# A fused cross-attention kernel: seven normalisations moved to ScalarE, the output product split in two parts, and a second range of natural keys loaded instead of turned

## The chip, the cores and the metric

The kernel runs on the 8 cores of one Trainium2 chip, one launch, no communication between cores. Each core takes 4 of the 32 batch rows. The metric is the device time in microseconds of the slowest core. The times of the kernel before are 114.84, 113.66 and 114.55 us, with the median 114.55 us.

## The reference

What is computed, for x of 32 x 56 x 256, a context of 32 x 1500 x 128 and a mask over the 1500 keys:

```python
# layer 0: one head, gate, rms norm
memory_proj = memory @ W_mem.T
attn = softmax(hidden_states @ memory_proj.T / sqrt(256))
memory_context = attn @ memory_proj
gate = sigmoid(concat([hidden_states, memory_context]) @ W_gate.T + b_gate)
x = rmsnorm(hidden_states + gate * memory_context, norm_w)

# layer 1: 16 heads of 64, masked; then feed-forward
q = layernorm(x, ln_q_g, ln_q_b) @ Wq * 64 ** -0.5
k, v = split(media @ Wkv)                      # media is the same context
attn = softmax(where(media_mask, q @ k.T, -big))
x = x + tanh(attn_gate) * ((attn @ v) @ Wo)
h = layernorm(x, ln_ff_g, ln_ff_b)
x = x + tanh(ff_gate) * (gelu(h @ W1) @ W2)
```

## The kernel before

A core has two halves of two batch rows each (h = 0, 1), padded to 64 rows per batch row, so that a half fills 128 partitions. Every engine has its program written out by hand, in one fixed order; the engines meet by semaphores only. An engine takes its instructions in order, so a wait holds all that stands behind it.

**Layer 0.** For each half the scores against the turned context (`scores0`) come in three key ranges of 500 keys. VectorE takes the maxima (`maxima0`), ScalarE the exponentials (`exp0`), TensorE turns the probabilities (`probs0_T`), ScalarE or VectorE copies them back (`probs0_in`), and `contexts0` multiplies them with the context in natural order (keys on the partitions). For half 0 the natural keys of ranges 0 and 1 are made from the turned ones: TensorE turns them (`context_T(c, j)`, four transposes of 125 x 128 each), and ScalarE or VectorE copies them out (`context_in`). Range 2 is loaded (`load_natural`, 512 KB). `gate_rows`, `gate_bias`, `gate_z` and `gate_m` make the gate, and then come the row statistics and the normalised rows (`rows1`). A flag over the mask (`any_attended`, `find_general`, `any_general`, `general_in`) chooses between a usual path, which looks at the last 375 keys only, and a general one. With these inputs the usual one, `fast()`, runs.

**Layer 1.** The weights of the keys are drawn into the queries (`queries1`, `absorb`), so that the scores go against the context itself. There are 28 score tiles of 128 rows and 375 keys, 7 for each batch row. A tile n goes through `score_tile` (TensorE, three products of reduced fp32 parts, hi and lo), `masked` (VectorE), `exp_tile` (ScalarE, with the row sum), `reciprocal` and `normalise` (VectorE), `probs_T` (TensorE, three transposes), `probs_hi` (ScalarE) and `probs_lo` (VectorE). `attend(u)` multiplies groups of 3, 2 and 2 tiles with the context's parts; `outputs_in(u)` (ScalarE) empties the one bank of `attend`, and `attend(u + 1)` waits for it. `values(h, k)` applies the value weights, `values_in` copies them to the tile `vT`, and `attention_out(h, part)` multiplies with `wo` in plain fp32, 8 products of 256 columns for each half. Then follow `residual`, `hat2`, `rows2`, `hidden` and `feed_forward_out`; the last works with two parts of each operand (`second_hi`, `second_lo`, `hidden_hi`, `hidden_lo`), three products for each one.

**Parts of the context.** ScalarE rounds the last 375 keys (`context_hi` for the turned ones, `values_hi` for the natural ones), and GpSimd makes the rest that is left over (`context_lo`, tile `cT_lo`; `values_lo`, tile `cn_lo`). GpSimd also makes the mask's bias (`mask_bias`), powers of -0.5 (`row_scale`, `norm_scale`, `stats2`) and paddings.

**Loads.** SyncE issues all loads from one queue, in this order: x and W_mem, the mask's rows, three ranges of half 0, the natural keys, two gate weights, the bias, half 1's ranges with the rows and Wq between them, the key weights, the mask's tail, the natural context of half 1, the value weights. Three large loads of 1 MB wait:

```python
            sp.wait_ge(pe_s0[1], 3)
            sp.wait_ge(p_cT, HALVES)
            load(w2, w2_in_d, w2_in)

            sp.wait_ge(pe_c0[1], 3)
            load(wo[:, :, :], wo_in_d, wo_in)
```

`w2` goes into the place of half 1's turned context, so it waits for both `context_lo` (`p_cT`); `wo` goes into the place of the half 1 probabilities, and is issued behind `w2`. `w1` waits for the last `queries1`.

Of the kernel before, what the change touches and what calls it, by code (L numbers as in the profile page):

```python
# [11 lines left out]
def xattn_kernel(nc, xt_wmem, gate_w, gate_x, rows, bias_row, ctxt_in, nat_in_d, ctx_in, mask, mask_tail, wq_in_d, wkt_in_d, wv_in_d, wo_in_d, w1_in_d,  # L12
# [28 lines left out]
    RING = 8  # L41
    WARM = 9
# [4 lines left out]
    with ExitStack() as stack:  # L47
# [8 lines left out]
        def sem(name):  # L56
# [76 lines left out]

        ident = sb("ident", [128, 128])
        first = sb("first", [128, 128])
# [10 lines left out]
        one4 = sb("one4", [NB, 1])  # L146
# [13 lines left out]
        flags = sb("flags", [NB, 1])  # L160
# [6 lines left out]
        NATB = ((3, 4), (5, 7))  # L167
# [22 lines left out]
        pe_nat, nat_T = [[[sem(f"{n}{c}{j}") for j in range(J)] for c in range(2)] for n in ("pe_nat", "nat_T")]  # L190
# [21 lines left out]
            sem(n) for n in ("v_u2", "p_r3", "v_hat2", "pe_hatT2", "v_ffT", "a_ffT")]  # L212
        pe_h, a_gelu, pe_y, v_out = [sem(n) for n in ("pe_h", "a_gelu", "pe_y", "v_out")]
        a_hhi, v_hlo, a_w2hi, v_w2lo = [sem(n) for n in ("a_hhi", "v_hlo", "a_w2hi", "v_w2lo")]
        p_hpad = sem("p_hpad")
# [34 lines left out]
        def _(sp):  # L250
# [9 lines left out]
            def load_natural():  # L260
                load(ctx0[:, 2].rearrange("p j t e -> p (j t e)"), nat_in_d, nat_in)
# [16 lines left out]
            load_ctxT(1, 1)  # L278
            load_wq(0)
            load_ctxT(1, 2)  # L280
# [21 lines left out]
        def _(pool):  # L302
# [78 lines left out]
            values_lo(0)  # L381
            stats(0)
            row_scale(0)
            norm_scale(0)
            mask_bias(0)
            context_lo(0)
            context_lo(1)
            mask_bias(1)
            mask_bias(2)
            general = is_general(nc.gpsimd)  # L390
            with pool.If(general == 0):
                values_lo(1)
                mask_bias(3)
                stats(1)
                norm_scale(1)
                row_scale(1)
                stats2(0)
                hidden_pads(pe_o, len(GROUPS))
                stats2(1)
            with pool.Else():  # L400
# [3 lines left out]
                general_inputs()  # L404
                hidden_pads(a_o, TILES)
# [3 lines left out]
        def _(act):  # L409
# [103 lines left out]

            def probs_hi(n):
# [224 lines left out]
        def _(dve):  # L739
# [227 lines left out]
            def general_path():  # L967
# [20 lines left out]
                for k in range(4):  # L988
                    second_lo(k)
# [743 lines left out]
```

## Time and profile before

| | |
|---|---|
| median of 3 runs | 114.55 us (113.66 to 114.84) |
| profiled execution, its own time | 114.25 us |
| its span (first to last instruction, slowest core) | 112.4 us; the 8 cores 111.0 to 112.4 us |
| granted TensorE clock of the cores | 0.995 to 1.000 |
| TensorE busy | 105.7 us (94%) |
| VectorE busy | 73.9 us (66%) |
| ScalarE busy | 64.0 us (57%) |
| GpSimd busy | 20.2 us (18%) |
| loaded from HBM | 12.06 MB |

The span is the profiled time less what lies around it, here 1.85 us. Busy time of TensorE is modelled: its matmuls overlap, so a single one's duration is longer than the distance from one start to the next. That distance (the pitch) is what an added or removed matmul costs while TensorE never stops. The clock was at the upper of its two levels (2.4 GHz) through the whole span.

### The profile page before, as it was taken

How to read it: one execution, taken by the hardware profiler on the slowest of the kernel's cores; microseconds unless marked ns; L12 is line 12 of the kernel's file. 1: busy time of each engine (PE TensorE's matmuls, PEld its weight loads, DVE VectorE, ACT ScalarE, POOL GpSimd, SP SyncE). 2: the span in 40 equal slices, each digit the busy share in tenths (PEclk: the TensorE clock that was granted, in tenths of full speed). 3: DMA queues.
4: the chain of work that ended last, by engine and by line, in shares of the span. 5: the costliest groups of instructions: out<-in, count | busy, mean ns of one | idle time of the engine just before them, and what ended most of it. 6: DMA issues, size and time to landing. Idle time of an engine off the chain costs nothing.

```text
span 112.4 us, 2408 instructions; the slowest of 8 cores (111.0 to 112.4 us)
## 1 busy us (share of the span) xinstructions
PE 105.7 (94%) x838; PEld 93.9 (83%) x838; DVE 73.9 (66%) x222; ACT 64.0 (57%) x162; POOL 20.2 (18%) x32
## 2 busy tenths in 40 slices
PE   6947999999999999999999999999999999999980
PEld 6945578645998888998999998999999988999970
DVE  0073677287059999997669688898996555751610
ACT  5001652115889757595876689698887675155400
POOL 5000006032913996023000000000000030200000
PEclk9999999999999999999999999999999999999999
DMA  3898999999700086500007300000000000000011
GB/s 89 220 288 296 332 287 339 320 347 343 288 35 6 0 289 242 222 0 0 0 0 248 131 0 3 0 6 0 0 0 3 0 6 0 0 3 6 3 55 50
DMA packets 3338, 12.52 MB, mean 111 GB/s; under 512 B 373, under 2 KB 762, under 8 KB 2938
## 3 DMA queue, kind: packets, MB, share of 16 engines
q1 hardware_dynamic: 3322, 12.32, 32.9%
q8 instruction: 8, 0.13, 0.5%
q14 instruction: 8, 0.07, 0.2%
HBM read 12.06 MB, written 0.26 MB: 110 GB/s over the span
## 4 chain that ended last, share of the span: by engine, by line
PE 88%; DMA 7%; issue 1%; SPq 1%; DVE 0%; ACT 0%; ACTq 0%
PE ps L1357 9%; PE ps L1316 7%; DMA ctxT<-in_ctxt 7%; PE ps L1414 6%; PE ps L1398 6%; PE ps L1265 5%; PE ps L1344 5%; PE ps L1237 5%; PE ps L1372 5%; PE ps L1374 4%; PE ps L1373 4%; PE ps L1346 4%; PE ps L1345 4%; PE ps L1330 4%; PE ps L1388 3%; PE ps L1244 3%
## 5 line engine op out<-in xcount | busy, mean ns | idle before, releaser
L511 ACT ACTIVATE ctxT<-ctxT,cmin 128x375 f32<-128x375 f32 x28 | 16.9, 606 | 3.4 <-DVE cmin L888 3.3
L905 DVE TENSOR_TENSOR pT_lo<-ps,pT_hi 125x384 fp32r<-125x384 f32 x28 | 14.6, 550 | 4.6 <-ACT pT_hi L520 4.4
L888 DVE CUSTOM_DVE_ANT_0 ctxT<-ps,mbias 128x375 f32<-128x375 f32 x28 | 14.9, 542 | 2.1 <-issue 1.6
L520 ACT ACTIVATE pT_hi<-ps 125x384 fp32r<-125x384 f32 x28 | 12.8, 491 | 3.7 <-PE ps L1357 3.7
L1357 PE MATMUL ps<-ident,ctxT 128*125 128x128 f32 x84 | 12.1, 276 | 0.0
L1357 PEld LDWEIGHTS ps<-ident,ctxT 128*125 128x125 f32 x84 | 11.2, 187 | 0.4
L1372 PE MATMUL ps<-pT_hi,cn_hi 125*128 125x256 f32 (+1 forms) x36 | 11.5, 319 | 0.1
L899 DVE TENSOR_SCALAR ctxT<-ctxT,rsum 128x375 f32<-128x375 f32 x28 | 11.3, 430 | 0.0
L1344 PE MATMUL ps<-cT_hi,q_hi 128*128 128x376 f32 x28 | 10.8, 386 | 0.0
L1374 PE MATMUL ps<-pT_hi,cn_lo 125*128 125x256 f32 (+1 forms) x36 | 10.8, 300 | 0.0
L1373 PE MATMUL ps<-pT_lo,cn_hi 125*128 125x256 f32 (+1 forms) x36 | 10.8, 300 | 0.0
L357 POOL TENSOR_TENSOR small<-small,neg_half 128x1 f32<-128x1 f32 x2 | 1.5, 740 | 45.1 <-DVE small L917 45.1
L1346 PE MATMUL ps<-cT_hi,q_lo 128*128 128x376 f32 x28 | 9.3, 334 | 0.0
L1345 PE MATMUL ps<-cT_lo,q_hi 128*128 128x376 f32 x28 | 9.3, 333 | 0.0
L1316 PEld LDWEIGHTS ps<-lnT,wq 128*128 128x128 f32 x64 | 7.4, 192 | 0.7 <-issue 0.6
L1316 PE MATMUL ps<-lnT,wq 128*128 128x112 f32 x64 | 7.7, 276 | 0.3 <-ACT lnT L487 0.3
L1237 PE MATMUL ps<-ctxT,q0T 128*64 128x500 f32 x24 | 5.9, 598 | 2.0 <-DMA ctxT<-in_ctxt 2.0
L1398 PE MATMUL ps<-wo,vT 128*128 128x256 f32 x32 | 7.7, 379 | 0.0
L525 ACT ACTIVATE oT<-ps 128x256 f32<-128x256 f32 (+1 forms) x12 | 5.0, 419 | 4.5 <-PE ps L1374 4.3
L1414 PE MATMUL ps<-ffT,wq 128*128 128x112 f32 x64 | 7.4, 274 | 0.0
L1414 PEld LDWEIGHTS ps<-ffT,wq 128*128 128x128 f32 x64 | 7.4, 192 | 0.1
L1372 PEld LDWEIGHTS ps<-pT_hi,cn_hi 125*128 125x128 f32 x36 | 6.8, 189 | 0.5 <-issue 0.5
(138 smaller groups left out, 224.2 us busy)
## 6 DMA issues: line engine op xcount, KB each, us to landing
ctxT<-in_ctxt SPq DMA_DIRECT2D x6, 500.0 KB, 10.1
ctx<-in_ctx SPq DMA_DIRECT2D x2, 768.0 KB, 18.9
wq<-in_wq SPq DMA_DIRECT2D x2, 512.0 KB, 15.0
ctxT<-in_w SPq DMA_DIRECT2D x1, 1024.0 KB, 6.0
wo<-in_wo SPq DMA_DIRECT2D x1, 1024.0 KB, 5.9
wq<-in_w SPq DMA_DIRECT2D x1, 1024.0 KB, 6.1
ctx<-in_nat SPq DMA_DIRECT2D x1, 512.0 KB, 10.4
wkT<-in_wkt SPq DMA_DIRECT2D x1, 512.0 KB, 17.8
```

The source lines that it names most:

```text
L511: nc.scalar.activation(v, v, ACT.Exp, bias=cmin[:, n:n + 1], scale=-1.0, accum_out=sums[:, n:n + 1]).then_inc(a_exp, 1)
L888: v.tensor_tensor_reduce(out=sc[:, n % RING, :], in0=ps[:, SB[n % 2], ODD:ODD + CH], in1=mbias[:, b, :], scale=-1.0, scalar=-NEG, op0=ALU. ...
L905: v.tensor_tensor(pT_lo[0:KP, u % 2, :, cols], transposed(n), pT_hi[0:KP, u % 2, :, cols].bitcast(fp32), ALU.subtract).then_inc(v_pT, 1)
L1316: ins = mm(ps[:, QB[h][k], i * T:(i + 1) * T], wq[:, k, t, i * 128:(i + 1) * 128], lnT[:, t, :], start=(t == 0), stop=(t == DT - 1))
L1344: mm(bank, q_hi[:, b, cols], cT_hi[:, b, :], start=True, stop=False)
L1345: mm(bank, q_hi[:, b, cols], cT_lo[:, b, :], start=False, stop=False)
L1357: ins = tr(ps[0:KP, TBANK + n % TB, t * 128:(t + 1) * 128], sc[:, n % RING, t * KP:(t + 1) * KP], ident[:, :])
L1372: mm(ps[:, OB, 0:w], cn_hi[0:KP, b, t, :], hi, start=(t == 0), stop=False)
L1373: mm(ps[:, OB, 0:w], cn_hi[0:KP, b, t, :], lo, start=False, stop=False)
L1374: ins = mm(ps[:, OB, 0:w], cn_lo[0:KP, b, t, :], hi, start=False, stop=(t == KT - 1))
L1398: ins = mm(ps[:, ATTB[h], 0:D], vT[:, h, j].rearrange("p j s -> p (j s)"), wo[:, j, :], start=(j == 0), stop=(j == HP - 1))
L1414: ins = mm(ps[:, W1B[h][k], i * T:(i + 1) * T], w1[:, t, f * 128:(f + 1) * 128], ffT[:, t, :], start=(t == 0), stop=(t == DT - 1))
```

## The change

1. `ACT_NORMS = (3, 7, 11, 17, 20, 23, 25)`: the normalisation of these 7 of 28 tiles is done by ScalarE. The 28 reciprocals of one column become 14 of two columns (`reciprocals`), so a pair waits for both of its exponentials.
2. `attention_out` works with two parts of each operand: `output_hi` (ScalarE, 4 pieces of 128 x 512) and `output_lo` (VectorE, 4 pieces) split `wo`; `values_in` now writes the rounded part and `values_lo` (VectorE, 4 pieces of 128 x 448) the rest. It has three products where it had one, 48 in all in place of 16. Its first part for half 0 comes later in the order.
3. The gate's bias goes in two rounded parts (`bias_hi`, `bias_lo`); the load of the bias waits for nothing now.
4. `context_T` and `context_in` remain for range 0 only. Ranges 1 and 2 of the natural keys of half 0 are one load of 1 MB in the place of the one of 512 KB.
5. All engines' orders are written anew: `context_lo(0)` comes first on GpSimd, `values_hi(0)` and with it `values_lo(0)` come later; half 1's third range is loaded ahead of Wq; `normalise`, `output_hi`, `output_lo`, `second_hi`, `second_lo` stand between the other steps.

The core of the diff:

```diff
+    ACT_NORMS = (3, 7, 11, 17, 20, 23, 25)
...
             def load_natural():
-                load(ctx0[:, 2].rearrange("p j t e -> p (j t e)"), nat_in_d, nat_in)
+                load(ctx0[:, 1:3].rearrange("p c j t e -> p (c j t e)"), nat_in_d, nat_in)
...
-            sp.wait_ge(p_step, 3)
-            load(bgate[0:1, :], bias_row, bias_in)
+            load(bgate[:, :], bias_row, bias_in)
...
+            def value_pads(scored, count):
+                pool.wait_ge(scored, count)
+                g.memset(v_parts[:, :, :, :, S:SP].bitcast(fp32), 0.0).then_inc(p_vpad, 1)
...
+            def bias_hi():
+                act.wait_ge(bias_in, 16)
+                act.wait_ge(p_bg, 1)
+                nc.scalar.activation(bg_hi[0:1, :], bgate[:, :], ACT.Copy).then_inc(a_bghi, 1)
...
+            def normalise(n):
+                act.wait_ge(v_rs, n // 2 + 1)
+                nc.scalar.activation(sc[:, n % RING, :], sc[:, n % RING, :], ACT.Copy,
+                                     scale=rsum[:, n:n + 1]).then_inc(a_prob, 1)
...
+            def output_hi(k):
+                act.wait_ge(wo_in, 16)
+                nc.scalar.activation(wo_hi[:, 2 * k:2 * k + 2, :], wo[:, 2 * k:2 * k + 2, :],
+                                     ACT.Copy).then_inc(a_wohi, 1)
...
-            def reciprocal(n):
-                dve.wait_ge(a_exp, n + 1)
-                v.reciprocal(rsum[:, n:n + 1], sums[:, n:n + 1]).then_inc(v_rs, 1)
+            def reciprocals(m):
+                dve.wait_ge(a_exp, 2 * m + 2)
+                v.reciprocal(rsum[:, 2 * m:2 * m + 2], sums[:, 2 * m:2 * m + 2]).then_inc(v_rs, 1)
...
+            def values_lo(h, k):
+                dve.wait_ge(a_v, HALVES * h + k + 1)
+                v.tensor_tensor(v_lo[h][:, 4 * k:4 * k + 4, :, 0:S],
+                                ps[:, VB[h][k], 0:4 * T].rearrange("p (k j s) -> p k j s", k=4, j=J),
+                                v_hi[h][:, 4 * k:4 * k + 4, :, 0:S].bitcast(fp32), ALU.subtract).then_inc(v_vlo, 1)
+
+            def output_lo(k):
+                part = slice(2 * k, 2 * k + 2)
+                dve.wait_ge(a_wohi, k + 1)
+                v.tensor_tensor(wo_lo[:, part, :], wo[:, part, :], wo_hi[:, part, :].bitcast(fp32),
+                                ALU.subtract).then_inc(v_wolo, 1)
...
             def gate_bias(h):
-                pe.wait_ge(bias_in, 16)
+                pe.wait_ge(v_bglo, 1)
                 pe.wait_ge(p_const, 2)
-                ins = mm(ps[:, 7, 0:D], first[:, :], bgate[:, :], start=False, stop=(h == 1))
+                mm(ps[:, 7, 0:D], first[:, :], bg_hi[:, :], start=False, stop=False)
+                ins = mm(ps[:, 7, 0:D], first[:, :], bg_lo, start=False, stop=(h == 1))
...
                 for j in range(2 * part, 2 * part + 2):
-                    ins = mm(ps[:, ATTB[h], 0:D], vT[:, h, j].rearrange("p j s -> p (j s)"), wo[:, j, :],
-                             start=(j == 0), stop=(j == HP - 1))
+                    hi, lo = [part[h][:, j].rearrange("p j s -> p (j s)") for part in (v_hi, v_lo)]
+                    mm(ps[:, ATTB[h], 0:D], hi, wo_hi[:, j, :], start=(j == 0), stop=False)
+                    mm(ps[:, ATTB[h], 0:D], hi, wo_lo[:, j, :], start=False, stop=False)
+                    ins = mm(ps[:, ATTB[h], 0:D], lo, wo_hi[:, j, :], start=False, stop=(j == HP - 1))
```

**GpSimd, from the first rest of the context to the branch.** `cn_lo<-ctx0` is `values_lo(0)`, `cT_lo` is `context_lo`, `mbias` is `mask_bias`, `small` are the row statistics. Before:

```order
L328 TENSOR_TENSOR cn_lo<-ctx0,cn_hi 125x768 [waits v_v3,a_cn]
L344 TENSOR_SCALAR small<-ssq 128x1 [waits a_ssq]
L345 TENSOR_SCALAR small<-ssq 128x1
L349 TENSOR_TENSOR small<-small,neg_half 128x1 [waits v_u]
L353 TENSOR_TENSOR small<-small,neg_half 128x1 [waits p_v]
L333 TENSOR_SCALAR mbias<-mask_u8 128x375 [waits mask_in]
L320 TENSOR_TENSOR cT_lo<-ctxT,cT_hi 128x752 [waits a_cT] x2
L333 TENSOR_SCALAR mbias<-mask_u8 128x375 [waits mask_in] x2
```

The same stretch in the changed kernel:

```order
L330 TENSOR_TENSOR cT_lo<-ctxT,cT_hi 128x752 [waits a_cT]
L358 TENSOR_SCALAR small<-ssq 128x1 [waits a_ssq]
L359 TENSOR_SCALAR small<-ssq 128x1
L363 TENSOR_TENSOR small<-small,neg_half 128x1 [waits v_u]
L343 TENSOR_SCALAR mbias<-mask_u8 128x375 [waits mask_in]
L338 TENSOR_TENSOR cn_lo<-ctx0,cn_hi 125x768 [waits v_v3,a_cn]
L367 TENSOR_TENSOR small<-small,neg_half 128x1 [waits p_v]
L343 TENSOR_SCALAR mbias<-mask_u8 128x375 [waits mask_in] x2
L330 TENSOR_TENSOR cT_lo<-ctxT,cT_hi 128x752 [waits a_cT]
```

The second `cT_lo`, which releases the load of `w2` and with it that of `wo`, now stands behind `values_lo(0)`, `norm_scale(0)` and two more `mask_bias`.

**ScalarE, layer 1, from `outputs_in(0)` on.** `oT` is `outputs_in`, `pT_hi` is `probs_hi` (tiles 5 and 6 here), `sq_junk` is `squares(1)`, `ctxT,sums` is `exp_tile`. Before:

```order
L525 ACTIVATE oT<-ps 128x384 [waits pe_o]
L520 ACTIVATE pT_hi<-ps 125x3x128 [waits pe_o,pe_pT] x2
L481 ACTIVATE x1<-x1,small 128x256 [waits v_hat,p_rstd]
L475 ACTIVATE sq_junk,ssq<-ya 128x256 [waits v_fused]
L525 ACTIVATE oT<-ps 128x256 [waits pe_o]
L511 ACTIVATE ctxT,sums<-ctxT,cmin 128x375 [waits v_s] x2
```

The same stretch in the changed kernel:

```order
L551 ACTIVATE oT<-ps 128x384 [waits pe_o]
L546 ACTIVATE pT_hi<-ps 125x3x128 [waits pe_o,pe_pT] x2
L576 ACTIVATE wo_hi<-wo 128x512 [waits wo_in]
L496 ACTIVATE sq_junk,ssq<-ya 128x256 [waits v_fused]
L551 ACTIVATE oT<-ps 128x256 [waits pe_o]
L502 ACTIVATE x1<-x1,small 128x256 [waits v_hat,p_rstd]
L480 ACTIVATE gates<-rows3 128x2 [waits rows_in]
L532 ACTIVATE ctxT,sums<-ctxT,cmin 128x375 [waits v_s] x2
```

A wait for the load of `wo` (`output_hi(0)`) now stands ahead of `squares(1)` and of `outputs_in(1)`, for which `attend(2)` waits.

**ScalarE, from the last copy of half 0's queries to the branch.** `q_hi` is `queries_hi`, `cn_hi` is `values_hi(0)`, `cT_hi` is `context_hi(1)`, `p0Tb` is `probs0_in(1, 1)`. Before, `values_hi(0)` came ahead of the gate's copies, and here stood:

```order
L506 ACTIVATE q_hi<-ps 128x4x2x56 [waits pe_a] x4
L450 ACTIVATE p0Tb<-ps 125x512 [waits pe_p0T1]
L417 ACTIVATE cT_hi<-ctxT 128x752 [waits ctxT_in12]
```

Now:

```order
L527 ACTIVATE q_hi<-ps 128x4x2x56 [waits pe_a] x4
L442 ACTIVATE cn_hi<-ctx0 125x768 [waits nat_in]
L433 ACTIVATE cT_hi<-ctxT 128x752 [waits ctxT_in12]
L466 ACTIVATE p0Tb<-ps 125x512 [waits pe_p0T1]
```

`values_hi(0)` has moved from ahead of the gate to behind `queries_hi(0, 1, 1)`, and `probs0_in(1, 1)` behind two copies.

## Rows read from the trace of the kernel before

**Rows 1.** The page: busy time of the engines, and the chain that ended last.
```profile
PE 105.7 (94%) x838; PEld 93.9 (83%) x838; DVE 73.9 (66%) x222; ACT 64.0 (57%) x162; POOL 20.2 (18%) x32
...
PE 88%; DMA 7%; issue 1%; SPq 1%; DVE 0%; ACT 0%; ACTq 0%
```

**Rows 2.** Waits of TensorE: who waited for whom, total us, times, longest.
```profile
PE ps L1237 <- DMA ctxT<-in_ctxt: 2.0, 1, 2.0
PE ps L1195 <- DVE yd L1146: 1.1, 1, 1.1
PE ps L1316 <- ACT lnT L487: 0.3, 1, 0.3
```

**Rows 3.** Chain of waits in order of time: start us, us, engine, line, count.
```profile
13.38 0.44 PE ps L1225 x4
...
16.31 0.87 PE ps L1218 x4
...
92.56 3.46 PE ps L1398 x16
```

**Rows 4.** Timeline of TensorE, second and last of 42 matmuls of `feed_forward_out`: start us, us.
```profile
104.26 0.28 PE L1427 MATMUL ps<-rest_r,h_hi 128*128 128x256 f32 x1
...
108.96 0.28 PE L1428 MATMUL ps<-late,h_lo 128*128 128x256 f32 x1
```

**Rows 5.** DMA issues in a short window each: KB each, us from issue to landing.
```profile
pack<-in_gate_w SPq DMA_DIRECT2D x1, 256.0 KB, 11.0
...
ctxT<-in_w SPq DMA_DIRECT2D x1, 1024.0 KB, 6.0
```

**Rows 6.** Timeline of SyncE's queue: start us and us of the issue.
```profile
3.42 0.84 SPq L252 DMA_DIRECT2D pack<-in_gate_w  x1
...
37.32 0.33 SPq L252 DMA_DIRECT2D ctxT<-in_w  x1
```

**Rows 7.** Windows: us, busy of each engine, granted clock, DMA share, GB/s.
```profile
18.00:20.00 2.00, 2.00 (x31) 1.77 (x28) 1.40 (x4) 0.00 (x0) 1.57 (x1) 1.00 1.02 347
...
41.50:42.00 0.50, 0.50 (x5) 0.50 (x4) 0.50 (x3) 0.00 (x0) 0.50 (x1) 1.00 1.09 459
...
65.00:92.00 27.00, 27.00 (x226) 25.79 (x224) 22.21 (x77) 21.11 (x58) 1.06 (x3) 1.00 0.01 2
```

**Rows 8.** Timeline of GpSimd: start us, us, operation, count, idle before.
```profile
17.73 1.83 POOL L328 TENSOR_TENSOR cn_lo<-ctx,cn_hi 125x768 fp32r<-125x768 f32 x1 [15.39 <-DVE v L801]
...
25.25 0.60 POOL L353 TENSOR_TENSOR small<-small,neg_half 128x1 f32<-128x1 f32 x1
...
35.43 1.80 POOL L320 TENSOR_TENSOR cT_lo<-ctxT,cT_hi 128x752 fp32r<-128x752 f32 x1 [4.13 <-ACT cT_hi L417]
37.31 3.08 POOL L333 TENSOR_SCALAR mbias<-mask_u 128x375 f32<-128x375 uint8 x2
```

**Rows 9.** Timeline of ScalarE.
```profile
32.50 1.43 ACT L506 ACTIVATE q_hi<-ps 128x448 fp32r<-128x448 f32 x3
...
35.25 0.83 ACT L426 ACTIVATE cn_hi<-ctx 125x768 fp32r<-125x768 f32 x1
...
49.03 0.43 ACT L475 ACTIVATE sq_junk<-ya 128x256 f32<-128x256 f32 x1
...
49.54 0.39 ACT L525 ACTIVATE oT<-ps 128x256 f32<-128x256 f32 x1
```

**Rows 10.** Timeline of TensorE at the first product of `attend(2)`.
```profile
50.31 0.28 PE L1372 MATMUL ps<-pT_hi,cn_hi 125*128 125x256 f32 x1
```

**Rows 11.** Lines: shapes, count, busy us, mean ns, idle before.
```profile
L511 ACT ACTIVATE ctxT<-ctxT,cmin 128x375 f32<-128x375 f32 x28 | 16.9, 606 | 3.4 <-DVE cmin L888 3.3
...
L899 DVE TENSOR_SCALAR ctxT<-ctxT,rsum 128x375 f32<-128x375 f32 x28 | 11.3, 430 | 0.0
...
L552 ACT ACTIVATE late<-ctxT 128x512 fp32r<-128x512 f32 x4 | 2.5, 626 | 0.0
```

**Rows 12.** Timeline of VectorE, `hat2(0)`.
```profile
91.52 0.55 DVE L922 TENSOR_SCALAR ya<-x,mv,small 128x256 f32<-128x256 f32 x1 [0.74 <-POOL small L357]
```

More of the change, by code:

```diff
@@ L131, in xattn_kernel @@
         mbias = sb("mbias", [128, NB, CH])
+        v_hi, v_lo = [[parts[:, k] for parts in (v_parts0, v_parts)] for k in range(2)]
         ident = sb("ident", [128, 128])
-        first = sb("first", [128, 128])
+        first = sb("first", [128, 128], f32r)
         warm = yd[:, 0, 0:128]
@@ L404, in _ @@
                 general_inputs()
+                value_pads(a_o, TILES)
                 hidden_pads(a_o, TILES)
@@ L587, in general_path @@
                         queries_hi(1, k, r)
+                for k in range(4):
+                    output_hi(k)
                 values_in(0, 0)
@@ L624, in fast @@
                 probs_hi(6)
-                rms(0)
+                output_hi(0)
                 squares(1)
                 outputs_in(1)
+                rms(0)
+                gates_tanh()
                 exp_tile(8)
                 exp_tile(9)
+                outputs_in(2)
+                exp_tile(10)
                 rows_in(1)
+                exp_tile(11)
                 probs_hi(7)
-                exp_tile(10)
-                exp_tile(11)
                 exp_tile(12)
@@ L640, in fast @@
                 probs_hi(9)
+                second_hi(0)
+                probs_hi(10)
                 queries_hi(1, 0, 0)
-                probs_hi(10)
                 queries_hi(1, 0, 1)
-                gates_tanh()
+                output_hi(1)
+                output_hi(2)
                 probs_hi(11)
@@ L983, in general_path @@
                         queries_lo(1, k, r)
+                for k in range(4):
+                    output_lo(k)
+                values_lo(0, 0)
+                values_lo(0, 1)
                 residual(0)
@@ L989, in general_path @@
                     second_lo(k)
+                values_lo(1, 0)
+                values_lo(1, 1)
                 residual(1)
@@ L1100, in fast @@
-                reciprocal(21)
-                reciprocal(22)
+                probs_lo(17)
+                masked(24)
+                values_lo(0, 0)
+                masked(25)
+                probs_lo(18)
+                reciprocals(11)
                 normalise(21)
-                probs_lo(17)
-                probs_lo(18)
-                masked(24)
                 normalise(22)
-                reciprocal(23)
-                masked(25)
                 probs_lo(19)
-                reciprocal(24)
@@ L1111, in fast @@
                 probs_lo(20)
-                normalise(23)
-                reciprocal(25)
+                values_lo(0, 1)
+                reciprocals(12)
+                normalise(24)
                 masked(26)
-                normalise(24)
-                normalise(25)
                 probs_lo(21)
                 probs_lo(22)
+                masked(27)
                 probs_lo(23)
-                masked(27)
+                reciprocals(13)
+                normalise(26)
+                normalise(27)
@@ L1348, in probs_T @@
             def probs_T(n):
-                pe.wait_ge(v_prob, n + 1)
+                if n in ACT_NORMS:
+                    pe.wait_ge(a_prob, ACT_NORMS.index(n) + 1)
+                else:
+                    pe.wait_ge(v_prob, n + 1 - sum(m < n for m in ACT_NORMS))
                 if n >= TB:
@@ L1484, in general_path @@
                 for part in range(4):
-                    attention_out(1, part)
+                    attention_out(1, part, usual=False)
                 for part in range(2):
```

322 lines of the change are left out of this document (164 added, 158 removed).

## The prediction

> **What bounds the kernel now.** I read the page first. TensorE is busy 94% of the span, and 88% of the chain that ended last is its own work [rows 1]. Its waits sum to 3.4 us, and all three lie before 27.2 us: the first keys' load, the start, one normalised row [rows 2]. From there to its last matmul at 109.2 us it never waits. VectorE (66%) and ScalarE (57%) follow it. So the time is TensorE's pitches added up, and the change can act in two ways only: it takes pitches away, or it opens a gap in that unbroken row. A gap is found by following, at each place where an engine's order is new, what its first wait waits for, and who stands behind.
>
> The profiled execution took 114.25 us; the median of the runs shown is 114.55, 0.3 above. I sum against 114.25 and add 0.3 at the end.
>
> **Term A, the output product.** 16 matmuls of 256 columns in plain fp32 go. The last 8 of them stand as 16 records in 3.46 us of the chain [rows 3], 0.43 us for each product. The new form has the shape of `feed_forward_out`: there 40 pitches lie between 104.26 and 108.96 us [rows 4], 0.1175 us each, so three of them cost 0.35. Gain 16 x 0.08 = 1.28 us. These matmuls are TensorE's own, in a stretch without waits, so nothing hides the gain.
>
> **Term B, the turned keys.** `context_T(1, 0)` and `(1, 1)` go: four transposes are 0.44 us of the chain [rows 3], together 0.88. I count 0.5 of it: after the flag's matmul, `contexts0(0, 0)` must wait for VectorE's small flag operation, which the longer row of transposes used to cover. Bounds: 0.88 if it stays covered, 0 if a load is late. The loads are pushed: 512 KB more at the 347 GB/s of this stage [rows 7] are 1.5 us for everything behind. The gate weights landed at 3.42 + 11.0 = 14.4 us [rows 5, 6] and would now land at 15.9; their product was at 16.3 [rows 3] and moves to about 16.0. It fits by a hair. The bias, behind them, now holds `gate_weights_in` on ScalarE and `contexts0_join` on VectorE; both have about 1 us. The later loads of this stage have over 1 us each.
>
> **Term C, the gate's bias.** Twice one fp32 product for two reduced ones, less 0.2 each: both times TensorE goes on to wait for a copy (`gate_z`, `queries1`), so 0; at best -0.4.
>
> **Term D, the pieces of the values.** `attention_out(1, 0)` now stands behind `values_in(1, 0)` and VectorE's `values_lo(1, 0)`, which has `hat2(0)` ahead of it. `hat2(0)` ended at 92.07 [rows 12], a subtraction of that size takes 0.5 to 0.6 us, so 92.6 against 92.4 us for the product's start before. I take +0.25; bounds 0 and 0.7. In half 0 the products have moved behind by whole tiles, so 0 there. GpSimd's `value_pads` has nothing late ahead of it.
>
> **Term E, the load of `wo`.** This is the step to which the prediction holds. Before, `wo` was needed only by the product at 73 us. Now ScalarE waits for it at `output_hi(0)`, and `squares(1)` and `outputs_in(1)` are behind that wait. When does it land? Along the new order: the last `queries_hi` ended at 33.93 us [rows 9] and comes 0.5 earlier, 33.4 (term B). `values_hi(0)`, 0.83 [rows 9], ends at 34.2. GpSimd then has `values_lo(0)` 1.83, `norm_scale(0)` 0.60, two `mask_bias` 3.08 and `context_lo(1)` 1.80 [rows 8]: 34.2 + 7.3 and some distances = 41.6 us, where it ended at 37.2 before. `w2` is issued at 41.7 instead of 37.32 [rows 6], `wo` 0.4 us behind it. `w2` lands 6.0 us after its issue [rows 5], 47.7, and the second MB needs from 2.3 us at 459 GB/s to 3.0 at 347 [rows 7]: `wo` lands at 50.0 to 50.7. If the two overlap at their start it is 49.4; with half a microsecond more on GpSimd, 51.3. I take 50.1, near the fast end, since the 459 GB/s were measured on this very transfer, with nothing else in the queue.
>
> The Trainium skill, "DMA: Bandwidth & Descriptors", section "Where 436 GB/s comes from", sets about 358 GB/s from HBM for one core as the limit that binds such a transfer. The row of 459 GB/s is above that; by the page the second MB would take 2.9 us, the landing would be 50.6 and the result 0.5 us longer than my sum.
>
> ScalarE reaches `output_hi(0)` at about 48 us, as `probs_hi(6)` ended at 48.75 before and all is half a microsecond to one earlier. After the landing it needs 0.52 for `output_hi(0)` (a copy of 128 x 512 has 0.63 [rows 11], less the overlap), 0.51 from `squares(1)` to `outputs_in(1)` and 0.39 for that [rows 9], 1.42 in all. `attend(2)` starts at 51.55 instead of 50.31 [rows 10]: **+1.24 us**, and what had been gained before it is swallowed. Bounds, from 49.4 and 51.3: +0.5 and +2.5. VectorE has `variance(1)` waiting on the same squares, with `masked(9)` behind it; `attend(2)` itself takes 1.06 us and covers that. TensorE does not win the gap back, since it has no other waits to shorten.
>
> **Term F, the seven normalisations.** VectorE loses 7 x 0.43 and 14 reciprocals, and gains four subtractions for `wo` and four for the values; ScalarE gains 7 of at most 0.61 (an exponential of the same shape) and 4 copies of 0.63 [rows 11]. From 65 to 92 us ScalarE was busy 21.1 of 27, VectorE 22.2 [rows 7]. I price F at nothing: what hides it is the distance of one to three tiles between `exp_tile` and `probs_T`. If that cover is gone, see the second rival.
>
> **The sum.** B, C and the early gains end in the wait of term E, so it is 114.25 + 1.24 (E) - 1.28 (A) + 0.25 (D) = 114.46, and with the 0.3 of the median **114.7 us**: no difference that can be seen (1% of this kernel, 1.15 us, is about what a measurement tells from no change). Its own range goes from E's and D's bounds: 113.7 to 116.4.
>
> **Rival 1, `wo` is in time.** If GpSimd is done by about 39 us, or ScalarE comes to `output_hi(0)` much later than I say, E is nothing, and B counts: 114.25 - 0.5 - 1.28 + 0.25 + 0.3 = 113.0 us, faster by 1.3%. For it: the transfers of a megabyte reached 459 GB/s [rows 7]. Against it: GpSimd's 7.3 us after `values_hi(0)` are fixed durations [rows 8], and the landing would have to be at 48.6.
>
> **Rival 2, ScalarE becomes the bound in the second half.** Four moved normalisations (17, 20, 23, 25) lie between 65 and 92 us, each between exponentials and `probs_hi`, on which VectorE and then `attend` wait. Four times 0.6 is 2.4 us; with them ScalarE has some 23.5 of 27 us, and VectorE, with six pieces for `wo`, `w2` and the values, stays at 22 or more. In a fixed order, one late `probs_hi` holds one product group. If two thirds of the 2.4 lie open, the time is 114.7 + 1.6 = 116.3 us, slower by 1.5%; from 1 us open on, it is outside no change. Against it: before, with 82% on VectorE in this stretch, TensorE waited for nothing [rows 2, 7].
>
> The Trainium skill, "ScalarE: Activation LUTs", section "Rules for kernel authors", says to give multiplications to VectorE and not to ScalarE. The rows agree as to price, 0.43 us there and about 0.6 here [rows 11]; by the rule this rival would be the likely one, and I hold it less likely, since what counts is whose queue has room.
>
> **Rival 3, the early loads.** If the gate weights or the bias land a microsecond later than 15.9 and 17, B turns into +0.5. But term E's chain starts from the same stage, so `wo` then lands 1 us later too: 115.7 us. I count it in the upper part of the forecast's range.
>
> **How the numbers follow.** Forecast with rival 3: 0.60, of which 0.05 below 113.4, 0.45 within 1%, 0.10 above 115.7. Rival 1: 0.23, of which 0.20 faster, 0.03 within. Rival 2: 0.17, of which 0.04 within and 0.13 slower. Faster 0.25, same 0.52, slower 0.23. The range reaches from rival 1's 113.0 to rival 2's 116.3; outside are the lower half of rival 1 and the tail above, under 2 in 10.
>
> **What would show it.** In the changed profile: a wait of `attend(2)` for `oT` of about 2 us near 50 us, ScalarE idle before `wo_hi` with the load of `wo` as releaser, `wo` issued near 42.1 us; 48 output products at a pitch of 0.118 us; at 33.4 us the first score tile instead of 34.2; a short wait of `attention_out(1, 0)` for `v_parts`. No ScalarE idle at `wo_hi` means rival 1. Waits of TensorE for `pT_hi` or `pT_lo` after 65 us mean rival 2. The prediction is wrong as a whole if the early stage moves by more than 1 us, or if TensorE's clock falls in the new waits.

## The result and the profile after

The changed kernel takes **120.28 us** (median of 4 runs, 120.03 to 120.72); the kernel before took 114.1 us beside it (4 runs, 113.4 to 114.84). The ratio is 1.0531, 95% interval [1.0481, 1.058]: slower by 5.3%. The forecast was 114.7 us and the range ended at 116.3, so the prediction was wrong: where it said no visible difference, the kernel is slower. (Where a range below ends above 128 us, one run was disturbed on a whole die; the ratios leave it out.)

The profiled execution took 120.03 us. Its page, slowest core (core 6): busy time, the granted clock in 40 slices, and the chain that ended last.

```profile
span 118.2 us, 2423 instructions; the slowest of 8 cores (113.6 to 118.2 us)
PE 105.0 (89%) x846; PEld 93.8 (79%) x846; DVE 74.4 (63%) x209; ACT 69.4 (59%) x173; POOL 20.6 (17%) x35
...
PE   6939989989999999704999999999999998999990
...
PEclk9999999999999999975599999999999999999999
...
PE 63%; DMA 20%; POOL 6%; ACT 3%; SPq 2%; issue 2%; DVE 1%; POOLq 0%; ACTq 0%
```

TensorE was 94% busy and 88% of the chain before [rows 1]; now it is 89% and 63%, and 20% of the chain is DMA: 9% the load of `wo`, and 11% the gate weights' load at the start, where 7% had been the first keys' load. The clock, at full speed in every slice before, is 0.7 in slice 18, in which TensorE has a 0, and half in slices 19 and 20, in which it works again.

Waits of TensorE on core 6 (who waited for whom; total us, times, longest):

```profile
PE ps L1429 <- ACT oT L551: 5.2, 1, 5.2
PE ps L1291 <- DMA ctxT<-in_ctxt: 1.8, 1, 1.8
...
PE ps L1272 <- DMA pack<-in_gate_w: 0.5, 1, 0.5
...
PE ps L1459 <- issue: 0.3, 1, 0.3
PE ps L1318 <- DVE slow_row L804: 0.3, 1, 0.3
```

Before there were three waits of 3.4 us in sum, all before 27.2 us [rows 2]. The new one of 5.2 us is `attend(2)` for `oT`. Its chain, on three engines. First GpSimd (start us, us, operation), whose `context_lo(1)` (L330) is now last of five operations and ends at 41.97 (37.2 before, [rows 8]):

```profile
34.34 1.86 POOL L338 TENSOR_TENSOR cn_lo<-ctx,cn_hi 125x768 fp32r<-125x768 f32 x1 [5.11 <-ACT cn_hi L442]
36.16 0.57 POOL L367 TENSOR_TENSOR small<-small,neg_half 128x1 f32<-128x1 f32 x1
36.82 3.28 POOL L343 TENSOR_SCALAR mbias<-mask_u 128x375 f32<-128x375 uint8 x2
40.18 1.79 POOL L330 TENSOR_TENSOR cT_lo<-ctxT,cT_hi 128x752 fp32r<-128x752 f32 x1
```

SyncE's queue issues `w2` (it goes into the space of `ctxT`) as soon as that is done, and `wo` 0.4 us behind it. Before, 4.0 us lay between the two: `w2` was issued at 37.32 [rows 6], and `wo` so:

```profile
41.31 0.33 SPq L252 DMA_DIRECT2D wo<-in_wo  x1
...
wo<-in_wo SPq DMA_DIRECT2D x1, 1024.0 KB, 5.9
```

In the changed kernel the two landings, with the issues ahead of them (KB each, us to landing), are:

```profile
42.06 0.33 SPq L261 DMA_DIRECT2D ctxT<-in_w  x1
42.44 0.43 SPq L261 DMA_DIRECT2D wo<-in_wo  x1
...
ctxT<-in_w SPq DMA_DIRECT2D x1, 1024.0 KB, 7.2
wo<-in_wo SPq DMA_DIRECT2D x1, 1024.0 KB, 10.9
```

So `w2` landed at 49.3 and `wo` at 53.3 us. ScalarE, with the idle time before each operation and its releaser:

```profile
47.11 0.87 ACT L546 ACTIVATE pT_hi<-ps 125x384 fp32r<-125x384 f32 x2 [0.29 <-PE ps L1414]
53.31 0.63 ACT L576 ACTIVATE wo_hi<-wo 128x512 fp32r<-128x512 f32 x1 [5.33 <-DMA wo<-in_wo]
53.85 0.40 ACT L496 ACTIVATE sq_junk<-ya 128x256 f32<-128x256 f32 x1
...
54.24 0.36 ACT L551 ACTIVATE oT<-ps 128x256 f32<-128x256 f32 x1
```

And TensorE around the gap, then its windows (us, busy of PE, PEld, DVE, ACT, POOL, clock, DMA share, GB/s):

```profile
49.18 0.33 PE L1400 MATMUL ps<-cT_hi,q_lo 128*128 128x376 f32 x1
54.75 0.55 PE L1429 MATMUL ps<-pT_hi,cn_hi 125*128 125x256 f32 x1 [5.24 <-ACT oT L551]
55.10 0.41 PE L1430 MATMUL ps<-pT_lo,cn_hi 125*128 125x256 f32 x1
55.31 0.41 PE L1431 MATMUL ps<-pT_hi,cn_lo 125*128 125x256 f32 x1
...
52.00:54.00 2.00, 0.00 (x0) 0.00 (x0) 0.00 (x0) 0.69 (x2) 0.00 (x0) 0.50 0.02 8
54.00:56.00 2.00, 1.25 (x6) 1.28 (x7) 1.28 (x6) 2.00 (x8) 1.36 (x4) 0.50 0.00 0
56.00:58.00 2.00, 2.00 (x9) 2.00 (x9) 0.25 (x1) 1.17 (x5) 1.96 (x2) 0.50 0.00 0
58.00:59.00 1.00, 1.00 (x6) 0.91 (x6) 0.56 (x2) 0.08 (x1) 0.96 (x1) 0.59 0.00 0
59.00:60.00 1.00, 1.00 (x10) 0.88 (x8) 0.83 (x3) 0.78 (x2) 0.55 (x1) 1.00 0.00 0
```

The wait costs twice. While TensorE stood still, the granted clock went to 0.50 (the 1.2 GHz level), and it stayed there for the first 4 us of the work that followed: the products have a pitch of 0.21 us instead of 0.1175 [rows 4].

**Where the time lies.** TensorE's order is fixed, so the time between two marks on it is the same on all eight cores to about 0.15 us where nothing waits, and the stage that lost time is found by subtraction. The marks are the first score tile, `attend(0)`, `values(0, 0)`, `values(1, 0)` and the last product. Here they are for the changed kernel (core 6), and for the same program with only two loads in another order (e6 below, core 2):

```profile
33.78 0.42 PE L1398 MATMUL ps<-cT_hi,q_hi 128*128 128x376 f32 x1
44.28 0.53 PE L1429 MATMUL ps<-pT_hi,cn_hi 125*128 125x384 f32 x1
74.38 0.99 PE L1445 MATMUL ps<-oT,wv 128*64 128x112 f32 x16
96.26 1.75 PE L1445 MATMUL ps<-oT,wv 128*64 128x112 f32 x32
114.73 0.28 PE L1490 MATMUL ps<-w_hi,h_lo 128*128 128x256 f32 x1
```

```profile
32.89 0.42 PE L1399 MATMUL ps<-cT_hi,q_hi 128*128 128x376 f32 x1
43.39 0.53 PE L1430 MATMUL ps<-pT_hi,cn_hi 125*128 125x384 f32 x1
66.23 0.99 PE L1446 MATMUL ps<-oT,wv 128*64 128x112 f32 x16
88.11 1.75 PE L1446 MATMUL ps<-oT,wv 128*64 128x112 f32 x32
106.67 0.28 PE L1491 MATMUL ps<-w_hi,h_lo 128*128 128x256 f32 x1
```

The stages are 10.50, **30.10**, 21.88, 18.47 us in the one and 10.50, **22.84**, 21.88, 18.56 in the other: the loss of 7.3 us lies in the second stage, and nowhere else.

### The profile page after: what moved, and what is told of

Its sections match the earlier page's. It is cut to its first block, busy times and chain, and to the rows that moved or that the text cites. A ratio compares the mean times of both kernels' runs of the same rounds, so it can differ in the third digit from the quotient of the medians.

```text
span 118.2 us, 2423 instructions; the slowest of 8 cores (113.6 to 118.2 us)
## 1 busy us (share of the span) xinstructions
PE 105.0 (89%) x846; PEld 93.8 (79%) x846; DVE 74.4 (63%) x209; ACT 69.4 (59%) x173; POOL 20.6 (17%) x35
## 4 chain that ended last, share of the span: by engine, by line
PE 63%; DMA 20%; POOL 6%; ACT 3%; SPq 2%; issue 2%; DVE 1%; POOLq 0%; ACTq 0%
DMA pack<-in_gate_w 11%; DMA wo<-in_wo 9%; PE ps L1370 6%; PE ps L1414 6%; PE ps L1476 6%; PE ps L1429 4%; PE ps L1431 4%; PE ps L1430 4%; PE ps L1398 3%; PE ps L1445 3%; PE ps L1384 3%; PE ps L1400 3%; POOL mbias L343 3%; PE ps L1399 3%; SPq L261 2%
## 5 line engine op out<-in xcount | busy, mean ns | idle before, releaser
L1398 PE MATMUL ps<-cT_hi,q_hi 128*128 128x376 f32 x28 | 10.9, 390 | 0.0
L949 DVE TENSOR_SCALAR ctxT<-ctxT,rsum 128x375 f32<-128x375 f32 x21 | 8.3, 421 | 0.2
L457 ACT ACTIVATE p<-ps,m 128x500 f32<-128x500 f32 x3 | 2.0, 678 | 9.0 <-DVE m L813 9.0
L1430 PEld LDWEIGHTS ps<-pT_lo,cn_hi 125*128 125x128 f32 x36 | 7.2, 201 | 0.0
## 6 DMA issues: line engine op xcount, KB each, us to landing
ctxT<-in_ctxt SPq DMA_DIRECT2D x6, 500.0 KB, 10.9
wo<-in_wo SPq DMA_DIRECT2D x1, 1024.0 KB, 10.9
```

The costliest lines, as they stand in the source:

```text
L1398: mm(bank, q_hi[:, b, cols], cT_hi[:, b, :], start=True, stop=False)
L1430: mm(ps[:, OB, 0:w], cn_hi[0:KP, b, t, :], lo, start=False, stop=False)
```

## The experiments

The theory after the result: the whole loss is the wait of `output_hi(0)` for `wo` and the half clock behind it; without it the change is a gain of about 1 us. Rivals: ScalarE's longer queue, the early loads, or the late issue in itself.

**e1: `context_lo(1)` early on GpSimd**, and on ScalarE `context_hi(1)`, which it needs, ahead of `values_hi(0)`. Both loads leave earlier.

```diff
             mask_bias(0)
+            context_lo(1)
             values_lo(0)
...
-            context_lo(1)
...
-            values_hi(0)
             context_hi(1)
+            values_hi(0)
```

> The changed kernel, but GpSimd makes the second cT_lo right behind the first mask_bias, ahead of the rest of the values, and ScalarE makes context_hi(1) ahead of values_hi(0). Late-load theory (wo comes late since its release was put behind 7 us of GpSimd work): w2 is issued near 36.2 us, wo near 41 and alone, lands near 47, output_hi(0) does not wait, the gap of 5.2 us and the half clock go, 112.7 us. Rival, queue theory (wo is slow whenever it is waited for this early): wo still lands after 50 us and the time stays over 116 us. Rival, the new order is slow elsewhere (28 tiles on ScalarE): over 115 us with waits after 65 us.

Measured: 113.16 us (112.75 to 114.17), ratio 0.992 [0.9884, 0.9956]. SyncE on core 3, and the landings:

```profile
36.18 0.33 SPq L261 DMA_DIRECT2D ctxT<-in_w  x1
41.45 0.33 SPq L261 DMA_DIRECT2D wo<-in_wo  x1
...
ctxT<-in_w SPq DMA_DIRECT2D x1, 1024.0 KB, 5.2
wo<-in_wo SPq DMA_DIRECT2D x1, 1024.0 KB, 5.3
```

No wait at `attend(2)` on any core. `wo` is issued only 1 us earlier than in the changed kernel and lands 6.6 us earlier (46.75 instead of 53.3): what changed is that `w2` has landed before (36.18 + 5.2 = 41.4) and `wo` has the queue to itself. The place of one operation on an engine that is 17% busy, with the copy ahead of it, decided 7 us.

**e2: `output_hi(0)` later.** The load stays late; its first reader moves behind the waiting work.

```diff
                 probs_hi(6)
-                output_hi(0)
                 squares(1)
...
                 queries_hi(1, 0, 1)
+                output_hi(0)
                 output_hi(1)
```

(and `output_lo(0)` likewise on VectorE.)

> The changed kernel, but output_hi(0) and output_lo(0) stand just ahead of output_hi(1) and output_lo(1), some 12 us later in the order; the loads are untouched. Late-load theory: wo still lands at 50 to 53 us, but nobody is held, 112.8 us. If the gap is made by something else than this one wait (for example by the two transfers slowing the engines, or by outputs_in(1)), TensorE still stops at attend(2) and the time stays over 117 us.

Measured: 113.38 us (113.06 to 114.41), ratio 0.9942 [0.9905, 0.9978]. `wo` takes 7.8 to 11.0 us here, as in the changed kernel, and lands at 49.7 to 54.3 us by core, and nobody is held. The times of e1 and e2 are half a microsecond above what was expected (112.7 and 112.8). So a slow landing alone costs nothing; it costs through what stands behind its first reader.

**e3: `wo` issued ahead of `w2`, both at once.**

```diff
+            sp.wait_ge(pe_c0[1], 3)
+            load(wo[:, :, :], wo_in_d, wo_in)
+
             sp.wait_ge(pe_s0[1], 3)
             sp.wait_ge(p_cT, HALVES)
             load(w2, w2_in_d, w2_in)
...
-            sp.wait_ge(pe_c0[1], 3)
-            load(wo[:, :, :], wo_in_d, wo_in)
```

> The changed kernel, but SyncE issues wo ahead of w2 (wo waits for contexts0(1, 2) alone, near 41 us; w2 for GpSimd, near 42). This parts the late release from the sharing of the queue. If sharing with w2 is what made 10.9 us of 6: wo lands near 47 to 48 us, w2 near 50, unused until 60, and the time is 112.9 us. If 8 cores loading at once are slow whatever the order: wo lands at 49 or later, TensorE still waits 1 to 2 us, 114.5 us.

Measured: 114.14 us (113.79 to 115.3), ratio 1.0012 [0.9976, 1.0048]. `wo` lands 4.7 to 7.2 us after its issue by core, `w2` 7.1 to 11.0: the long landing went over to whichever load is second, and the first is slowed too on some cores. On cores 0, 3 and 5 it took 7.2, and there `attend(2)` still waits 0.6 to 0.7 us. The time lies between the two that were expected (112.9 and 114.5), nearer to the second: that `wo` goes first gives back 6.1 of the 7.2 us that e6 gives back.

**e6: `wo` alone.** As e3, and `w2` is issued only when `wo` has landed. Every compute engine's order is the changed kernel's, and the issue of `wo` stays nearly as late (41.1 us in the mean of the cores, 42.0 in the changed kernel).

```diff
             sp.wait_ge(p_cT, HALVES)
+            sp.wait_ge(wo_in, 16)
             load(w2, w2_in_d, w2_in)
```

> The changed kernel, with wo issued ahead of w2, and w2 only once wo has landed. Issue of wo stays at about 42 us, output_hi(0) stays where it is. Theory (the overlap with the other load made wo's landing long): wo takes the 5 to 6 us that a load alone took, lands at 47 to 48 us on every core, attend(2) waits 0 to 0.3 us, the clock stays, time 113.4 to 113.8 us. Rival (the late issue alone is the cost, or the eight cores' loads slow one another whatever the order): wo takes 7 to 11 us again, attend(2) waits 2 us or more, the time is 116 us or more.

Measured: **113.11 us** (112.7 to 113.89), ratio 0.9912 [0.9877, 0.9946]. `wo` was issued at 40.6 to 41.7 us, landed 4.7 to 6.4 us later, no core waits at `attend(2)`, the clock is 0.995 or more. Core 4, the slowest:

```profile
41.67 0.33 SPq L261 DMA_DIRECT2D wo<-in_wo  x1
47.88 0.33 SPq L261 DMA_DIRECT2D ctxT<-in_w  x1
...
wo<-in_wo SPq DMA_DIRECT2D x1, 1024.0 KB, 6.1
ctxT<-in_w SPq DMA_DIRECT2D x1, 1024.0 KB, 4.9
```

This is the experiment that settles the cause: two loads change places and do not overlap, and 7.2 us are gone. Of these, e3 gives 6.1 to the places alone, and about 1 us is left for the overlap. The rival that the late issue alone costs has fallen, since of the issue only 0.9 us changed. The time is below both kernels.

**e5: e1 and e2 together.**

> Both mendings at once: context_lo(1) early on GpSimd (w2 and wo leave at 36.2 and 41.5 us) and output_hi(0)/output_lo(0) just ahead of output_hi(1)/output_lo(1). Theory (one wait, at output_hi(0), and each mending takes it away whole): the two do not add, the time is that of either alone, 113.1 to 113.4 us, ratio 0.990 to 0.995, no wait at attend(2). Rival (each mending removes a different piece): 112.7 us or less, ratio under 0.987.

Measured: 113.12 us (112.75 to 114.01), ratio 0.9892 [0.9843, 0.9942]. The intervals of e1, e2 and e5 overlap, and the median is that of e1: the two mendings do not add. It is one wait.

**e4 and e10: is the half clock a cost of its own?** The changed kernel, with unused fp32 matmuls ahead of `attend(2)`, 14 and then 24.

```diff
                 score_tile(10)
+                pe.wait_ge(v_zs, 1)
+                for _ in range(14):
+                    mm(ps[:, 7, 0:128], warm[:, :], warm[:, :], start=True, stop=True)
                 attend(2)
```

> The changed kernel with 14 unused fp32 matmuls of 128 columns (some 3.7 us of TensorE) ahead of attend(2), inside its wait; their result is read by nobody. Clock theory: the gap of 5.2 us on the slowest core let the clock fall to its lower level from 52 to 58.5 us, where 4.0 us of matmuls at the upper level's pitch stood for 2 us too much; with the gap filled the granted clock stays near 1.0 and the time falls by 1.5 to 2 us, to 118.5. If the clock fell for another reason, or its price is hidden by ScalarE's backlog behind the wait, the time stays at 120.3.

Measured: 119.54 us (119.32 to 129.68), ratio 1.0463 [1.0402, 1.0524]. The profiled core 2, the slowest, still stood for 2.5 us behind the filler; its clock was 0.92 from 54 to 56 us and 0.50 from 56 to 58. The filler was too short to decide, so a longer one:

> The changed kernel, with 24 unused fp32 matmuls ahead of attend(2) instead of 14; at 0.235 us each they end near 55.1 us, where the slowest core's attend(2) can start. The wait for wo stays. Theory (5.2 us of wait and about 2.5 us of half clock are two separate costs): the granted clock stays at full on every core, the slowest core's span is 110.5 + 5.2 + up to 0.5 = 116 us, the time about 117.8. Rival (the clock falls whatever the engine does in the wait, or costs nothing): the clock falls again and the time is 119.5 us or more.

Measured: 118.83 us (118.51 to 119.24), ratio 1.0388 [1.0353, 1.0423]. The slowest core, 0, around the filler, and two windows behind it:

```profile
49.36 5.52 PE L1588 MATMUL ps<-yd 128*128 128x128 f32 x48
55.72 0.36 PE L1429 MATMUL ps<-pT_hi,cn_hi 125*128 125x256 f32 x1 [0.84 <-ACT oT L551]
...
56.00:58.00 2.00, 2.00 (x16) 1.97 (x15) 1.54 (x6) 2.00 (x8) 2.00 (x3) 1.00 0.00 0
58.00:60.00 2.00, 2.00 (x18) 1.89 (x17) 1.83 (x9) 1.74 (x7) 1.92 (x2) 1.00 0.00 0
```

`attend(2)` starts a microsecond later than in the changed kernel, and the kernel is 1.45 us faster: behind the filler the clock is 1.00 and the pitch 0.12 us. On this core the second stage is 29.22 us = 22.84 + 6.36 of filler and wait, with nothing left over that can be seen. On e4's core 2 it is 30.17 = 22.84 + 5.75 of filler and wait + 1.6, which is the half clock again. In the changed kernel it is 30.10 = 22.84 + 5.24 of wait + 2.02, and these 2.0 us are the half clock. Theory confirmed; only its time was a microsecond too good, since `wo` landed later on two cores (54.3 and 54.0 us, cores 0 and 2) than I had assumed.

**e7: term A alone.** On e1; the product in plain fp32 again, all else as it is (the low part of the values is made and not used, so the output product lacks it).

```diff
-                    mm(ps[:, ATTB[h], 0:D], hi, wo_hi[:, j, :], start=(j == 0), stop=False)
-                    mm(ps[:, ATTB[h], 0:D], hi, wo_lo[:, j, :], start=False, stop=False)
-                    ins = mm(ps[:, ATTB[h], 0:D], lo, wo_hi[:, j, :], start=False, stop=(j == HP - 1))
+                    ins = mm(ps[:, ATTB[h], 0:D], hi.bitcast(fp32), wo[:, j, :],
+                             start=(j == 0), stop=(j == HP - 1))
```

> The version with context_lo(1) early, with TensorE's product alone put back to plain fp32 (v_hi by wo, one matmul for each of the 16 instead of three reduced ones; the copies and subtractions of the other engines stay, values_lo is made and not used). Theory (term A, 0.08 us a matmul): 16 x 0.08 = 1.28 us slower than the reduced form, 114.4 us, ratio to the kernel before 1.001 to 1.005. Rival (the reduced product only moved the end of the second half, or its gain is eaten by waits for the pieces): less than 0.6 us slower, ratio under 0.998.

Measured: 114.29 us (113.86 to 128.38), ratio 1.0 [0.9968, 1.0031], 0.8% above e1. By the marks (e1 and e7) the third stage is 21.88 and 22.40 us and the fourth 18.85 and 19.48 (to the last matmul's end), equal on all cores to 0.13 us: the reduced form gives 0.52 + 0.63 = 1.15 us.

**e8: term F alone.** On e1; `ACT_NORMS` empty, each of the seven normalisations on VectorE behind its neighbour.

> The version with context_lo(1) early, and the seven normalisations back on VectorE, each behind the one with the number below; VectorE has 7 x 0.43 = 3.0 us more, ScalarE 7 x about 0.6 = 4.2 us less. Theory (term F costs nothing, both queues have room): 113.2 us, within 0.3 of the version with them on ScalarE. Rival 1 (VectorE needs the relief, as it now makes the pieces of wo and the values too): waits of TensorE for pT_lo or for normalised rows after 65 us, up to 1.5 us longer. Rival 2 (ScalarE was too full): up to 0.5 us shorter.

Measured: 114.16 us (113.46 to 114.8), ratio 0.9994 [0.9959, 1.0028], 0.7% above e1. The stages, core 0:

```profile
33.72 0.42 PE L1398 MATMUL ps<-cT_hi,q_hi 128*128 128x376 f32 x1
44.56 0.53 PE L1429 MATMUL ps<-pT_hi,cn_hi 125*128 125x384 f32 x1
67.46 0.99 PE L1445 MATMUL ps<-oT,wv 128*64 128x112 f32 x16
89.79 1.75 PE L1445 MATMUL ps<-oT,wv 128*64 128x112 f32 x32
```

10.84, 22.90 and 22.33 us against 10.50, 22.84 and 21.88: VectorE without the relief costs 0.34 + 0.06 + 0.45 = 0.85 us. The theory, that it costs nothing, has fallen. The table of waits hardly lists it (one new row of 0.3 us for `oT`, on core 2); the marks do. It is Rival 1 of the expectation.

**e9: term B alone.** On e6; the second range is turned on TensorE again and copied out by ScalarE and VectorE, and only the third one, 512 KB, is loaded.

```diff
             context_T(1)
+            context_T1(0)
             probs0_T(0, 0)
+            context_T1(1)
...
-                load(ctx0[:, 1:3].rearrange("p c j t e -> p (c j t e)"), nat_in_d, nat_in)
+                load(ctx0[:, 2].rearrange("p j t e -> p (j t e)"), nat_in_d, nat_in)
```

> The version with wo alone in the queue (time 113.1 us, ratio 0.991), with term B undone: half 0's second natural key range is turned on TensorE again (two times four transposes, copied by ScalarE and VectorE), and only the third range, 512 KB, is loaded. Theory (the gain of the eight transposes is eaten in the same stage by waits for loads pushed 512 KB further and by the flag): the first score tile comes no later, the waits for the gate weights fall, the time is within 0.3 us of 113.1. Rival 1 (term B as predicted, and more): 0.4 to 0.9 us longer. Rival 2 (the longer load is a loss): 0.4 us shorter or more.

Measured: 114.16 us (113.21 to 114.86), ratio 0.9954 [0.9914, 0.9994], where e6 has 0.9912. The first score tile is at 34.21 us in the mean of the cores against 33.37 in e6, and the stage behind it is 0.2 us shorter, 0.6 us in all; by the timed ratios it is 0.5 us with intervals that overlap. In the profiles of the changed kernel and of the nine versions in which TensorE's order up to that mark is the same, the mean first score tile lies between 33.2 and 33.7 us, so e9's 34.2 is outside their spread, but the 0.6 is good to some tenths only. It is nearer to Rival 1 of the expectation (term B as predicted) than to the theory that the gain is eaten.

**e11: the gate weights one step later.** On e6.

```diff
-            gate_weights()
             contexts0(0, 1)
+            gate_weights()
```

> The version with wo alone in the queue (113.1 us), with TensorE's gate_weights one step later, behind contexts0(0, 1), so that the gate weights, pushed by the 512 KB, are waited for less (0.2 us in the mean of the cores, up to 1.2 on single ones). Theory (the push of the loads costs at this product): that wait goes, 0.2 us shorter in the mean and more on the slowest core, 112.8 us. Rival (gate_weights then comes late for gate_rows and the wait only moves): 113.1 us or longer.

Measured: 113.53 us (113.05 to 114.34), ratio 0.9938 [0.9911, 0.9965]. No gain: the wait for the gate weights went, and one of 0.3 us for `p0T` came at the product that moved ahead (L1319), in the mean of the cores. The best versions stay e1, e5 and e6, 113.1 to 113.2 us, about 1% below the kernel before.

## Why the prediction was wrong, point by point

| step | predicted | measured | by |
|---|---|---|---|
| A, output product | -1.28 | -1.15 | e7 against e1 |
| B, turned keys | -0.5 (0 to -0.88) | -0.6 by itself; first score tile no earlier | e9 against e6; marks |
| D, pieces of the values | +0.25 (0 to 0.7) | +0.43 | marks before and e1 |
| E, load of `wo` | +1.24 (0.5 to 2.5) | +7.3 | changed kernel, e6 |
| F, normalisations | 0 | the move alone -0.85; with all else that was changed -0.26 | e8 against e1; marks |

**Term E failed, in two of its numbers.** Its mechanism was the right one, step for step: GpSimd done at 41.6 us (41.97 in the trace), `w2` issued at 41.7 (42.06) and `wo` at 42.1 (42.44), ScalarE at `output_hi(0)` at about 48 (47.98), 1.42 us from the landing to `attend(2)` (53.31 to 54.75, 1.44). The first wrong number is the landing, taken as 50.1 with bounds 49.4 and 51.3; it was 53.3. Of the 3.2 us, 0.4 came with the issue, 1.2 because `w2` took 7.2 us and not the 6.0 that a load alone had taken [rows 5], and 1.6 because the second MB came 4.0 us behind the first instead of 2.3 to 3.0. The step that the second MB "needs from 2.3 us at 459 GB/s to 3.0 at 347" treated one core's best microsecond [rows 7] as a rate to go on with. Core 6 in the microseconds 44 to 51 moved 229, 401, 279, 287, 238, 426 and 205 GB/s, 295 in the mean, and by core `wo` took from 7.4 to 10.9 us. I had taken a landing near the fast end of the cores, while a kernel's time is that of the core which is worst off; "nothing else in the queue" was not quite true of that row either (`wo` had been issued at 41.31, before it began), and in the changed kernel it no longer held at all. The bound should have been the rate over the whole of a load with others in flight, and the page of before has it, in slices of 2.8 us:

```profile
GB/s 89 220 288 296 332 287 339 320 347 343 288 35 6 0 289 242 222 0 0 0 0 248 131 0 3 0 6 0 0 0 3 0 6 0 0 3 6 3 55 50
```

From the third slice to the eleventh, with many loads in flight, it is 287 to 347; the 347 that I took for the slow end [rows 7] is the top of these. At 287 GB/s 1 MB takes 3.7 us, an estimate: `wo` would land at 51.4, and the range above would have been wider.

The Trainium skill, "DMA: Bandwidth & Descriptors", section "Where 436 GB/s comes from", gives about 358 GB/s from HBM for one core. By it, an estimate, the landing moves in the right direction, to 50.6, which is 0.5 of the 3.2 us. Single microseconds of the traces are above it (451 GB/s on core 1 of the changed kernel, 44 to 45 us), the mean of core 6 over the two loads, 295, is below.

The second wrong number is one that was not there. The prediction named a fall of TensorE's clock as a thing that would make it wrong, but gave it no price and no chance. It was worth 2.0 us on the slowest core. With the landing right and the clock left out, the sum would have been 114.46 + 3.2 + 0.3 = 118.0 us; with 2.0 for the clock 120.0, where 120.28 was measured.

The sum of the measured column, with B's net of 0 and F's -0.26, is 7.3 - 1.15 + 0.43 - 0.26 = +6.3 us; the medians differ by 6.2. That it closes is in part by construction, as F's figure is a remainder.

**Term F was not nothing.** From the first score tile to the end it is 75.05 us before and 74.07 in e1; less A and D, 0.26 us of gain are left for F with all that came with it. That is itself two parts: e7, which has the plain product as before, is 0.7 us shorter up to `values(0, 0)` and 0.45 us longer behind it, D left out. Which of the reordered steps made either is not shown, since no run puts the old orders back. My cover, one to three tiles between `exp_tile` and `probs_T`, was taken for granted since TensorE waited for nothing there before. But VectorE got eight subtractions for `wo` and the values with this change, and e8 shows that without the relief 0.85 us open up. That the subtractions, and not the new order, made the relief necessary is likely but not shown. Rival 2 looked at the wrong engine. The Trainium skill, "ScalarE: Activation LUTs", section "Rules for kernel authors", would have multiplications on VectorE. The prices agree with it, 0.61 us on ScalarE against 0.42 on VectorE; the time does not: e8, which follows it, is slower by 0.85 us. Its VectorE is busy 24.2 of the 26 us from 62 to 88, its ScalarE 21.2 (23.0 and 22.7 in e1), so VectorE is the fuller queue there. The measurement decides.

**Term D** was right in kind and low in size: from the start of `values(1, 0)` to the product it was 2.02 us before (90.37 to 92.39) and 2.45 in e1 (88.97 to 91.42), of which the trace calls 0.33 a wait. **Term B** came out in e9, yet the first score tile is not earlier than before in the mean of the cores (33.17 before, 33.22 in e1): TensorE waits 0.7 us more in that stage (2.3 and 3.0 in the mean). Two of the waits are new: 0.3 for the flag's operation (L1318), which was predicted, and 0.2 in the mean of e1, up to 1.5 on single cores of the versions (e5, core 4), for the gate weights, which "fit by a hair" and did not on every core; the wait for the normalised row grew by 0.2. **Term C** was not tried alone.

Rival 1, `wo` in time, is what e1 and e6 are. It promised 113.0 against 114.55, a ratio of 0.986; they have 0.992 and 0.991, half a microsecond less gain: the early stage gave nothing net, D cost 0.2 more, and F's 0.26 made up for a part.

## What to carry to other kernels

When a change puts a wait for a load into an engine's fixed order, list what stands behind it in that order before asking when the load lands: moving the reader behind that work (e2), keeping a second load out of its way (e6), or freeing the buffer sooner on an idle engine (e1) each took the whole loss away. When two loads leave together, ask which one is waited for first: putting it first (e3) took most of the loss away. Price a landing under overlap from a row in which other loads were in flight, over as long as a whole load takes, and from the slowest of the cores. And any predicted gap of microseconds on a busy TensorE needs a second price, that of the clock behind it.

## What the runs showed of the hardware that I had not expected

- **Two loads of 1 MB issued together cost the second one nearly double.** Alone, a load took 4.7 to 6.6 us on the eight cores (e6). Issued 0.4 us apart on all eight cores, the first took 4.8 to 7.8 us and the second 7.4 to 10.9 (changed kernel), whichever of the two it was (e3: `w2` second, 7.1 to 11.0). Issued 4.0 us apart, in the kernel before, they took 4.7 to 6.0 and 5.1 to 6.7. The pair is not slower for it: from the first issue to the second landing it is 7.8 to 11.3 us in the changed kernel, 9.9 in the mean, and 9.6 to 12.5, 10.7 in the mean, one after the other (e6). The second load is late since it stands behind the first. Whether the eight cores together or the two loads on one core set the spread was not separated.
- **The clock's price depends on more than the length of the wait.** In the changed kernel, with the second stage's 22.84 us and the wait taken off, by core: wait 4.9 us, rest 2.3; 1.8, 1.7; 3.6, 1.6; 4.4, 1.7; 3.7, 1.7; 3.8, 1.7; 5.2, 2.0; and core 7 waited 3.1 us with a clock of 1.000 throughout, rest 0.2. The fall can come behind the wait: on core 1 the clock was still 1.00 when TensorE went on at 50.5 us, and 0.50 from 52 to 55. With 5.5 us of filler in the gap the mean clock was 0.996 or more on all eight cores (e10). Why core 7 was spared and core 1, with the shortest wait, was not, stays open.
